# Perceiver block: x loaded in order of use, both pairs normalised before the folds, four slots and row-wise ends in the output projections

## The chip, the cores and the metric

One core of a Trainium2 chip runs the whole block. The metric is the device time of one execution in microseconds, the median of the runs shown.

## The reference

The input x is 4 batch rows x 128 tokens x 1024, the context 4 x 2048 x 256; all is float32.

```python
x = x + xattn(layernorm(x), ctx)   # 16 heads, low-rank query and key maps, rotary context
x = x + attn(layernorm(x))         # 16 heads of 128, softmax over 128 tokens
x = x + ffn(layernorm(x))          # 1024 -> 4096 -> 1024, fp8 rounding emulated, relu squared

# the output projections of both attentions:
out = ctx_lat.reshape(b, s, H * K) @ Wo.T
out = jnp.einsum('bsf,fh->bsh', values, w_o)
```

## The kernel before

Every engine has its own program, and they meet by semaphores; the order on each engine is written out by hand. Products of float32 accuracy are three products of split operands, high times high, high times low and low times high (`product`, L66 to L68). ScalarE makes a high part by copying to the rounded type, VectorE or GpSimd the low part by subtracting it. Blocks end with a barrier, so the stages follow one another.

**Opening, `query_projection`.** `layer_norm` takes the batch rows in two pairs: statistics (L121), variance, a square root on ScalarE (L145), two normalised rows (L136). `turning` transposes a pair in eight slices on TensorE (L172) through four banks (4 to 7): ScalarE copies the high part (L180), VectorE subtracts the low part (L186), and that frees the bank. For each of eight pairs of heads TensorE multiplies two latent maps (`mixes`, L333), folds the mix into the query map (`folds`, L347), applies it to the turned x (`queries`) and absorbs the key map (`absorbed`). For the first pair of heads the queries are taken for one pair of batch rows after the other. SyncE loads all of it; loads of pair p from 2 on wait until the buffers of p - 2 are read. GpSimd rotates the context (`rotate`) once the cosine, sine and context loads have landed; cross-attention's first transposes of the context (L650) need the result.

**Cross-attention** follows, 64 steps of batch row and head. The change doesn't touch it.

**The middle, `middle`.** First comes the cross output projection (`output_projection`, instance `cross_out`): 16 heads, each a weight of 128 x 1024 (staged in `w`, split into `w_hi` and `w_lo`) and a source of 128 x 512 (`s_hi`, `s_lo`), two slots of each. Per head TensorE adds four row tiles of six products of 512 columns into all eight banks, bank 2t and 2t + 1 for batch row t. `weight_hi` waits until TensorE has finished the head that used the slot. The last two heads are interleaved so that the batch rows are complete one after the other. VectorE adds each row to x (L1100) and normalises for self-attention (`n2`); TensorE turns a pair of rows and multiplies it by head 0's query, key and value weights (`first_projections`), then the second pair. In `self_attention` ScalarE also scales, and VectorE rounds, the second MLP weight in 32 tiles (`scale_tile`, `round_tile`), stored by SyncE. ScalarE's order at this place, L1561 to L1567: pair 0's root and slices, the weights of the next projection, a first scaled tile, pair 1's root and slices. `following`, the self output projection, uses the same slots and ends like the first, then `n3` normalises for the MLP.

**`mlp`** begins with transposes of the normalised x (L1669). The change doesn't touch it.

## Time and profile before

| What | Value |
| --- | --- |
| Median of 3 runs | 1747.45 us (1745.46 to 1749.23) |
| The profiled execution | 1741.61 us |
| Its span | 1739.3 us |
| Mean granted clock of TensorE | 0.98 |
| TensorE busy | 1633.4 us, 94% |
| VectorE, ScalarE, GpSimd busy | 63%, 47%, 21% |

The span is what the trace covers; the 2.3 us between it and the execution's time lie around it. Matmuls are pipelined, so the busy times of neighbours overlap and a busy TensorE isn't one at its peak.

### The profile page before, as it was taken

To read this page: it belongs to the slowest core of one execution; us is meant where nothing else is said; L and a number is where in the kernel's file an instruction comes from. 1 tells how busy PE (TensorE), PEld (TensorE's weight loads), DVE (VectorE), ACT (ScalarE), POOL (GpSimd) and SP (SyncE) were. 2 spreads that over 40 slices of the span, in tenths; PEclk is the share of its full clock that TensorE was granted. 3 is DMA by queue.
4 is the path that set the end of the run, shared out by engine and by line. 5 is a ranking of instruction groups with operands and counts; after the bars stand their busy time and mean duration, and the time that the engine had idled before them with its cause. 6 is when DMAs were issued, how large, how long until landed. Compare 5 with 4: busy or idle time off the path is not lost. (4 is left out here: it accounts for less than half of the span.)

```text
span 1739.3 us, 27421 instructions
## 1 busy us (share of the span) xinstructions
PE 1633.4 (94%) x9463; PEld 1362.1 (78%) x9474; DVE 1094.4 (63%) x1587; ACT 817.5 (47%) x1618; POOL 358.8 (21%) x182
## 2 busy tenths in 40 slices
PE   6998999998999989999899998998999999996988
PEld 5886899887989878988799995787788888784433
DVE  5226666666666687666776761347757676447887
ACT  2224444453444555566566563235555565323453
POOL 2305300026000071000200001344434443241000
PEclk9999999999999999999999999999999999998999
DMA  8523222222222131111111112342535444221443
GB/s 320 191 72 134 72 76 88 77 74 96 84 84 72 48 115 52 56 60 48 43 66 60 54 43 67 133 145 100 178 148 203 156 164 162 73 96 61 145 121 121
DMA packets 58596, 180.91 MB, mean 104 GB/s; under 512 B 6464, under 2 KB 7616, under 8 KB 57792
## 3 DMA queue, kind: packets, MB, share of 16 engines
q1 hardware_dynamic: 58560, 180.45, 29.8%
q8 instruction: 21, 0.34, 0.1%
q14 instruction: 15, 0.12, 0.0%
HBM read 161.55 MB, written 18.87 MB: 104 GB/s over the span
## 5 line engine op out<-in xcount | busy, mean ns | idle before, releaser
L66 PE MATMUL bank<-xa_kn,xa_pt_hi 128*128 128x256 f32 x1024 | 293.0, 286 | 14.4 <-DVE xa_pt_lo L854 13.4
L67 PE MATMUL bank<-xa_kn,xa_pt_hi 128*128 128x256 f32 x1024 | 291.7, 285 | 0.0
L68 PE MATMUL bank<-xa_kn,xa_pt_lo 128*128 128x256 f32 x1024 | 291.6, 285 | 0.0
L854 DVE TENSOR_TENSOR xa_pt_lo<-bank,xa_pt_hi 128x512 fp32r<-128x512 f32 x256 | 170.6, 687 | 132.0 <-ACT xa_pt_hi L749 132.0
L794 ACT ACTIVATE xa_probs<-bank,xa_neg_max 128x512 f32<-128x512 f32 x256 | 172.6, 687 | 119.7 <-DVE xa_neg_max L868 119.7
L749 ACT CAST xa_pt_hi<-bank 128x512 fp32r<-128x512 f32 x256 | 143.9, 588 | 177.4 <-PE bank L662 177.4
L66 PE MATMUL bank<-xa_kt_hi,xa_qs_hi 128*128 128x512 f32 x512 | 220.3, 430 | 7.2 <-DVE xa_kt_lo L840 3.6
L849 DVE TENSOR_REDUCE xa_cmax<-bank 128x1 f32<-128x512 f32 x256 | 176.2, 690 | 69.6 <-PE bank L68 57.0
L66 PEld LDWEIGHTS bank<-xa_kn,xa_pt_hi 128*128 128x128 f32 x1024 | 198.3, 194 | 19.3 <-DVE xa_pt_lo L854 9.5
L68 PE MATMUL bank<-xa_kt_hi,xa_qs_lo 128*128 128x512 f32 x512 | 203.5, 398 | 0.0
L67 PE MATMUL bank<-xa_kt_lo,xa_qs_hi 128*128 128x512 f32 x512 | 202.6, 396 | 0.0
L67 PEld LDWEIGHTS bank<-xa_kn,xa_pt_hi 128*128 128x128 f32 x1024 | 198.3, 194 | 2.2
L68 PEld LDWEIGHTS bank<-xa_kn,xa_pt_lo 128*128 128x128 f32 x1024 | 198.3, 194 | 0.0
L630 POOL TENSOR_TENSOR xa_kn<-rope_kv,xa_kn 128x1024 fp32r<-128x1024 f32 x16 | 42.2, 2672 | 624.3 <-ACT xa_kn L745 623.7
L66 PE MATMUL bank<-xt_hi,sa_w_hi 128*128 128x512 f32 (+1 forms) x408 | 164.1, 402 | 3.5 <-DVE heads L1461 2.0
L662 PE MATMUL bank<-ident,xa_probs 128*128 128x128 f32 x1024 | 145.3, 275 | 14.1 <-DVE xa_pt_lo L854 7.4
L1280 POOL TENSOR_TENSOR sa_w_lo<-sa_w,sa_w_hi 128x1024 fp32r<-128x1024 f32 x48 | 122.3, 2551 | 162.6 <-ACT sa_w_hi L1364 162.6
L68 PE MATMUL bank<-xt_hi,sa_w_lo 128*128 128x512 f32 (+1 forms) x408 | 155.2, 380 | 0.0
L67 PE MATMUL bank<-xt_lo,sa_w_hi 128*128 128x512 f32 (+1 forms) x408 | 155.0, 380 | 0.0
L1071 POOL TENSOR_TENSOR op_w_lo<-op_w,op_w_hi 128x1024 fp32r<-128x1024 f32 x32 | 76.6, 2395 | 358.0 <-ACT op_w_hi L1049 358.0
L662 PEld LDWEIGHTS bank<-ident,xa_probs 128*128 128x128 f32 x1024 | 121.8, 142 | 34.5 <-issue 14.3
L1084 DVE TENSOR_TENSOR op_s_lo<-heads,op_s_hi 128x512 fp32r<-128x512 f32 x32 | 68.7, 2153 | 106.7 <-ACT op_s_hi L1053 106.7
(159 smaller groups left out, 3021.2 us busy)
## 6 DMA issues: line engine op xcount, KB each, us to landing
xa_w_tile<-in_ffn SPq DMA_DIRECT2D x96, 512.0 KB, 3.2
sa_w<-in_wqkv SPq DMA_DIRECT2D x48, 512.0 KB, 5.0
sa_f_raw<-in_ffn SPq DMA_DIRECT2D x32, 512.0 KB, 4.3
ml_w<-ffn SPq DMA_DIRECT2D x64, 256.0 KB, 2.7
qp_wlat<-in_wlat SPq DMA_DIRECT2D x16, 576.0 KB, 5.7
qp_wq<-in_wq SPq DMA_DIRECT2D x16, 512.0 KB, 4.8
rope_kv<-in_ctx SPq DMA_DIRECT2D x4, 2048.0 KB, 8.1
ffn<-xa_rounded SPq DMA_DIRECT2D x32, 256.0 KB, 2.0
```

The source lines that it names most:

```text
L66: pe.matmul(out, w_hi, m_hi, start=first, stop=False)
L67: pe.matmul(out, w_hi, m_lo, start=False, stop=False)
L68: return pe.matmul(out, w_lo, m_hi, start=False, stop=last)
L630: pool.tensor_tensor(kn[:, rows, DC:2 * DC], rope.kv[:, rows, :], kn[:, rows, 0:DC].bitcast(F32), ALU.subtract)\
L662: mm = pe.transpose(t_bank[c % 2][:, i * P:(i + 1) * P], probs[:, col:col + P], mem.ident[:, :])
L749: act.copy(pt_hi[:, c * QT:(c + 1) * QT, :], t_bank[c % 2][:, :].rearrange("p (t s) -> p t s", s=S)).then_inc(pt_hi_ready, 1)
L794: act.activation(probs[:, c * W:(c + 1) * W], s_bank[c][:, :], ACT.Exp, bias=neg_max[u][:, 0:1], scale=1.0, accum_out=csum[u][:, c:c + 1])\
L849: dve.tensor_reduce(cmax[:, c:c + 1], s_bank[c][:, :], AX_X, ALU.max).then_inc(chunk_max, 1)
L854: dve.tensor_tensor(pt_lo[:, rows, :], t_bank[c % 2][:, :].rearrange("p (t s) -> p t s", s=S), pt_hi[:, rows, :].bitcast(F32), ALU.subtrac ...
L1071: pool.tensor_tensor(w_lo[u][:, :], w[u][:, :], w_hi[u][:, :].bitcast(F32), ALU.subtract).then_inc(w_lo_ready, 1)
L1084: dve.tensor_tensor(s_lo[u][:, :], source(h), s_hi[u][:, :].bitcast(F32), ALU.subtract).then_inc(s_lo_ready, 1)
L1280: pool.tensor_tensor(w_lo[i][:, :], w[i][:, :], w_hi[i][:, :].bitcast(F32), ALU.subtract)\
```

## The change

In the opening, x rows 2 and 3 are loaded ahead of the first query map, and the third set of maps ahead of the rotary tables and the context. Both pairs of rows are normalised before the first mix is copied; TensorE turns all eight slices of a pair together, pair 0 before the folds and pair 1 after them, and takes the queries of all rows in one set. ScalarE and VectorE follow that order.

The output projections have four slots for split weights and sources; the staging `w` keeps two. Slots 2 and 3 lie in memory that self-attention uses for the tiles to be rounded, so those loads wait for the end of the cross projection, and the self projection's slots 2 and 3 wait for the last rounded tile. The last four heads are added row by row. In the cross projection the eight slices of pair 0 are turned between the last row's heads, through banks 0 to 3. ScalarE takes pair 1's root and slices ahead of the next projection's weights and the first scaled tile. The helper `layer_norm` is divided into `row` and `normalise`.

```diff
@@ -109,17 +109,28 @@
...
+    def row(dve, b, row_ready):
+        row_ready(b)
+        for s in range(2):
+            ins = dve.bn_stats(stats[:, b, s, :], x[:, b, s * W:(s + 1) * W])
+        if b % 2 == 0:
+            return
+        links[b // 2] = linker(dve, step[b // 2])
+        links[b // 2](ins)
     def vector(dve, g, row_ready):
-        link = linker(dve, step[g])
+        for b in (2 * g, 2 * g + 1):
+            row(dve, b, row_ready)
+        normalise(dve, g)
+    def normalise(dve, g):
+        link = links[g]
         rows, pair = (2 * g, 2 * g + 1), slice(2 * g, 2 * g + 2)
-        for b in rows:
-            row_ready(b)
-            for s in range(2):
-                ins = dve.bn_stats(stats[:, b, s, :], x[:, b, s * W:(s + 1) * W])
-        link(ins)
...
@@ -168,6 +179,8 @@
...
         if c >= len(banks[g]):
             pe.wait_ge(lo_ready, g * DT + c - len(banks[g]) + 1)
+        elif g >= 1 and banks[g] is banks[g - 1]:
+            pe.wait_ge(lo_ready, g * DT)
...
@@ -300,17 +313,18 @@
...
                 latent_maps(0)
-                query_map(0)
                 for b in range(2, B):
                     sp.dma_start(x[:, b, :], x_dram[b, :, :]).then_inc(x_in[b], 16)
+                query_map(0)
                 key_map(0)
-                latent_maps(1)
-                query_map(1)
-                key_map(1)
+                for p in (1, 2):
+                    latent_maps(p)
+                    query_map(p)
+                    key_map(p)
                 sp.dma_start(rope.cos[:, :, :], tables[0]).then_inc(rope.tab_in, 16)
                 sp.dma_start(rope.sin[:, :, :], tables[1]).then_inc(rope.tab_in, 16)
                 sp.dma_start(rope.kv[:, :, :], ctx_dram[0, :, :, :]).then_inc(rope.kv_in, 16)
-                for p in range(2, NP):
+                for p in range(3, NP):
...
@@ -349,20 +363,16 @@
...
-                def queries(p, pair=None):
+                def queries(p):
                     pe.wait_ge(fold_lo_ready, FB * p + FB)
                     if p >= 1:
                         pe.wait_ge(q_lo_ready, p)
                     for c in range(DT):
-                        tokens = slice(0, T)
-                        if pair is not None:
-                            pe.wait_ge(turn.lo_ready, pair * DT + c + 1)
-                            tokens = turn.place(pair, c)[1]
-                        mm = product(pe, q_bank[:, tokens], fold_hi[:, c, :], fold_lo[:, c, :],
-                                     xt_hi[:, c, tokens], xt_lo[:, c, tokens], c == 0, c == DT - 1)
-                        if pair is not None and c + 4 < DT:
-                            turn.slice_(pe, pair, c + 4)
+                        if p == 0:
+                            pe.wait_ge(turn.lo_ready, DT + c + 1)
+                        mm = product(pe, q_bank[:, :], fold_hi[:, c, :], fold_lo[:, c, :],
+                                     xt_hi[:, c, :], xt_lo[:, c, :], c == 0, c == DT - 1)
                     return mm
...
@@ -385,13 +395,12 @@
...
-                for c in range(4):
+                for c in range(DT):
                     turn.slice_(pe, 0, c)
                 folds(0)
-                queries(0, 0)
-                for c in range(4):
+                for c in range(DT):
                     turn.slice_(pe, 1, c)
-                queries(0, 1).then_inc(q_summed, 1)
+                queries(0).then_inc(q_summed, 1)
...
@@ -429,9 +438,9 @@
...
                 norm.scalar(act, 0)
+                norm.scalar(act, 1)
+                turn.scalar(act, 0)
                 fold_out(0)
-                turn.scalar(act, 0)
-                norm.scalar(act, 1)
                 turn.scalar(act, 1)
...
@@ -477,10 +486,10 @@
...
                 norm.vector(dve, 0, lambda b: dve.wait_ge(x_in[b], 16))
+                norm.vector(dve, 1, lambda b: dve.wait_ge(x_in[b], 16))
                 mix_out(0)
+                turn.vector(dve, 0)
                 fold_out(0)
-                turn.vector(dve, 0)
-                norm.vector(dve, 1, lambda b: dve.wait_ge(x_in[b], 16))
                 turn.vector(dve, 1)
...
@@ -1002,22 +1011,39 @@
...
+def more_slots(mem, slots):
...
+    with ExitStack() as shared:
+        def several(name, shape):
+            return [shared.enter_context(mem.nc.sbuf_tensor(f"op_{name}{u}", shape, F32R)) for u in (2, 3)]
+        slots.w_hi += several("w_hi", [P, D])
+        slots.w_lo += several("w_lo", [P, D])
+        slots.s += several("s", [P, 2, T])
...
@@ -1029,68 +1055,80 @@
...
     def sync(sp):
-        with sp.Fori(1, H // 2) as j:
-            for u in range(2):
-                load(sp, 2 * j + u, u, False)
-    def weight_hi(act, h, u, j, first):
-        act.wait_ge(w_in[u], 16 * j + 16)
-        if not first:
-            act.wait_ge(summed, h - 1)
+        for u in range(2, NS):
+            load(sp, u, u, False)
+        with sp.Fori(1, H // NS) as j:
+            for u in range(NS):
+                load(sp, NS * j + u, u, False)
+    def weight_hi(act, h, u, j):
+        act.wait_ge(w_in[u % 2], 32 * j + 16 * (u // 2) + 16)
+        if type(j) is not int:
+            act.wait_ge(summed, h - NS + 1)
+        elif u >= 2:
+            more_free(act)
         elif earlier is not None:
             act.wait_ge(earlier.rows_summed, B)
-        act.copy(w_hi[u][:, :], w[u][:, :]).then_inc(w_hi_ready, 1)
+        act.copy(w_hi[u][:, :], w[u % 2][:, :]).then_inc(w_hi_ready, 1)
...
     def scalar(act):
-        with act.Fori(1, H // 2) as j:
-            for u in range(2):
-                weight_hi(act, 2 * j + u, u, j, False)
-                source_hi(act, 2 * j + u, u)
+        for u in range(2, NS):
+            weight_hi(act, u, u, 0)
+            source_hi(act, u, u)
+        with act.Fori(1, H // NS) as j:
+            for u in range(NS):
+                weight_hi(act, NS * j + u, u, j)
+                source_hi(act, NS * j + u, u)
...
@@ -1118,25 +1156,44 @@
...
-    def tensor(pe):
...
+    def head_tiles(pe, h, u):
+        pe.wait_ge(w_lo_ready, h + 1)
+        pe.wait_ge(s_lo_ready, h + 1)
         for t in range(B):
-            if t == B - 1:
-                tile(pe, t, 0, False, False)
-            tile(pe, t, 1, False, True).then_inc(rows_summed, 1)
+            mm = tile(pe, t, u, False, False)
+        mm.then_inc(summed, 1)
+    def last_tiles(pe, t, heads):
+        for u in heads:
+            pe.wait_ge(w_lo_ready, H - NS + u + 1)
+            pe.wait_ge(s_lo_ready, H - NS + u + 1)
+            mm = tile(pe, t, u, False, u == NS - 1)
+        if u == NS - 1:
+            mm.then_inc(rows_summed, 1)
+    def tensor(pe, turn):
+        for u in range(2, NS):
+            head_tiles(pe, u, u)
+        with pe.Fori(1, H // NS - 1) as j:
+            for u in range(NS):
+                head_tiles(pe, NS * j + u, u)
+        last_tiles(pe, 0, (0, 1, 2))
+        last_tiles(pe, 1, (0, 1))
+        last_tiles(pe, 0, (3,))
+        last_tiles(pe, 1, (2, 3))
+        last_tiles(pe, 2, range(NS))
+        if turn is not None:
+            for c in range(DT // 2):
+                turn.slice_(pe, 0, c)
+        last_tiles(pe, 3, (0, 1))
+        if turn is not None:
+            for c in range(DT // 2, DT):
+                turn.slice_(pe, 0, c)
+        last_tiles(pe, 3, (2, 3))
...
@@ -1202,13 +1259,14 @@
...
+    more_slots(mem, slots)
+    f_raw, f_scaled, f_lift = [several(2, n, [P, D]) for n in ("f_raw", "f_scaled", "f_lift")]
...
@@ -1261,9 +1319,10 @@
...
             load_weight(0, i)
+        following.sync_first(sp)
+        sp.wait_ge(earlier.rows_summed, B)
         for u in range(2):
             load_tile(u, u)
-        following.sync_first(sp)
         for i in range(3):
             sp.wait_ge(w_lo_ready, i + 1)
             load_weight(1, i)
@@ -1291,15 +1350,15 @@
...
-                ahead = len(turn.banks[g])
-                for c in range(ahead):
+                ahead = len(turn.banks[g]) if g > 0 else DT
+                for c in range(ahead if g > 0 else 0):
                     turn.slice_(pe, g, c)
                 for i in range(3):
                     pe.wait_ge(w_lo_ready, i + 1)
                     for c in range(DT):
                         cols, tokens = slice(c * P, (c + 1) * P), turn.place(g, c)[1]
                         if i == 0:
-                            pe.wait_ge(turn.lo_ready, g * DT + c + 1)
+                            pe.wait_ge(turn.lo_ready, g * DT + c + 1 if g > 0 else DT)
...
@@ -1492,7 +1551,12 @@
...
+    def tiles_rounded(act):
+        act.wait_ge(f_ready, FT)
...
@@ -1507,15 +1571,16 @@
...
-        turn_banks = [mem.bank[2:4], mem.bank[5:8]]
+        turn_banks = [mem.bank[0:4], mem.bank[5:8]]
...
@@ -1561,10 +1626,8 @@
                 for g in range(PAIRS):
                     n2.scalar(act, g)
                     turn.scalar(act, g)
-                    if g == 0:
-                        self_out.scalar_weights(act)
-                        attention.scalar_second(act)
+                self_out.scalar_weights(act)
+                attention.scalar_second(act)
                 attention.scalar(act)
...
@@ -1584,9 +1647,15 @@
...
-                for g in range(PAIRS):
-                    n2.vector(dve, g, first_row_added)
-                    turn.vector(dve, g)
+                for b in range(2):
+                    n2.row(dve, b, first_row_added)
+                n2.normalise(dve, 0)
+                turn.vector(dve, 0, range(DT // 2))
+                n2.row(dve, 2, first_row_added)
+                turn.vector(dve, 0, range(DT // 2, DT))
+                n2.row(dve, 3, first_row_added)
+                n2.normalise(dve, 1)
+                turn.vector(dve, 1)
                 attention.vector(dve)
...
```

## Rows read from the trace of the kernel before

**Rows 1.** TensorE's busy time, from the page's first part.
```profile
PE 1633.4 (94%) x9463; PEld 1362.1 (78%) x9474; DVE 1094.4 (63%) x1587; ACT 817.5 (47%) x1618; POOL 358.8 (21%) x182
```

**Rows 2.** Waits of TensorE, 0 to 110 us: in total, times, longest.
```profile
PE bank L172 <- DVE heads L136: 5.1, 1, 5.1
```

**Rows 3.** The same, 1085 to 1250 us.
```profile
PE bank L66 <- DVE op_s_lo L1084: 1.9, 2, 1.7
```

**Rows 4.** The same, 1460 to 1620 us.
```profile
PE bank L66 <- DVE op_s_lo L1084: 1.7, 2, 1.5
```

**Rows 5.** Timeline of the opening: start, busy us, engine, line [idle before <-releaser].
```profile
4.06 1.37 SPq L305 DMA_DIRECT2D heads<-in_x  x2
...
16.43 4.21 PE L347 MATMUL bank<-qp_mix,qp_wq 128*128 128x64 f32 x32
...
25.79 2.46 DVE L121 BATCH_NORM_STATS2 n_stats<-heads 128x6 f32<-128x512 f32 x4
...
30.10 1.53 DVE L136 TENSOR_SCALAR heads<-heads,n_moments,n_rstd 128x1024 f32<-128x1024 f32 x2
...
32.82 1.71 DVE L186 TENSOR_TENSOR xt_lo<-bank,xt_hi 128x256 fp32r<-128x256 f32 x4 [1.19 <-ACT xt_hi L180]
...
38.07 0.59 ACT L423 CAST qp_q_hi<-bank 128x512 fp32r<-128x512 f32 x1 [0.86 <-PE bank L68]
...
54.02 3.68 PE L347 MATMUL bank<-qp_mix,qp_wq 128*128 128x64 f32 x32
```

**Rows 6.** Timeline of TensorE, 1170 to 1235 us.
```profile
1184.98 1.08 PE L172 MATMUL bank<-ident,heads 128*128 128x128 f32 x4 [3.30 <-DVE heads L136]
...
1202.59 0.88 PE L172 MATMUL bank<-ident,heads 128*128 128x128 f32 x6 [2.14 <-DVE heads L136]
...
1214.00 1.05 PE L1347 MATMUL bank<-sa_k,sa_q 128*128 128x128 f32 x8
...
1229.52 0.47 PE L66 MATMUL bank<-xt_hi,sa_w_hi 128*128 128x512 f32 x1 [2.00 <-DVE heads L1461]
```

**Rows 7.** Windows: length, busy (count) of PE, PEld, DVE, ACT, POOL, granted clock, DMA, GB/s.
```profile
1185.00:1190.00 5.00, 4.42 (x19) 3.78 (x19) 1.70 (x4) 1.49 (x4) 0.00 (x0) 0.50 0.00 0
1200.00:1205.00 5.00, 2.29 (x18) 1.88 (x18) 3.44 (x10) 1.03 (x4) 0.00 (x0) 1.00 0.04 15
```

**Rows 8.** Timeline, end of the self projection.
```profile
1588.80 1.27 DVE L1100 TENSOR_TENSOR heads<-bank,heads 128x512 f32<-128x512 f32 x2
...
1595.10 5.04 PE L1669 MATMUL bank<-ident,heads 128*128 128x128 f32 x32 [11.82 <-PEq L1522]
```

**Rows 9.** Timeline of GpSimd, late in the cross projection.
```profile
1166.00 2.39 POOL L1071 TENSOR_TENSOR op_w_lo<-op_w,op_w_hi 128x1024 fp32r<-128x1024 f32 x1 [3.01 <-ACT op_w_hi L1049]
```

**Rows 10.** DMA issues of x rows 2 and 3: KB each, median us to landing.
```profile
heads<-in_x SPq DMA_DIRECT2D x2, 512.0 KB, 9.6
```

**Rows 11.** Window of the opening (columns as above).
```profile
8.00:12.00 4.00, 2.45 (x12) 2.45 (x12) 1.92 (x5) 0.00 (x0) 0.00 (x0) 1.00 1.03 419
```

**Rows 12.** Timeline: end of the first rotation, and its first user.
```profile
59.82 1.27 POOL L239 TENSOR_TENSOR rope_kv<-rope_kv,rope_tmp 128x512 f32<-128x512 f32 x1
...
136.37 3.69 PE L650 MATMUL bank<-ident,rope_kv 128*128 128x128 f32 x32 [1.05 <-PEq L276]
```

**Rows 13.** Timeline of ScalarE at the join.
```profile
1193.56 2.00 ACT L1049 CAST op_w_hi<-op_w 128x1024 fp32r<-128x1024 f32 x2
...
1196.51 1.14 ACT L1377 ACTIVATE sa_f_lift<-sa_f_raw,w_inv 128x1024 f32<-128x1024 f32 x1
...
1207.61 1.28 ACT L1439 ACT_TABLE_LOAD   x1
...
1212.53 0.57 ACT L1402 COPY sa_k<-bank 128x512 f32<-128x512 f32 x1
```

**Rows 14.** Timeline of ScalarE, self projection, first reuse of a slot.
```profile
1502.14 1.05 ACT L1049 CAST op_w_hi<-op_w 128x1024 fp32r<-128x1024 f32 x1 [3.12 <-PE bank L68]
```

**Rows 15.** The same, cross projection.
```profile
1100.51 1.05 ACT L1049 CAST op_w_hi<-op_w 128x1024 fp32r<-128x1024 f32 x1 [8.72 <-DMA op_w<-in_wo]
```

78 lines of the change are left out of this document (37 added, 41 removed).

## The prediction, made before the changed kernel ran

> **What bounds the kernel now.** The busy line comes first [rows 1]: TensorE is busy 94% of the span, so a change that touches none of its products pays only where TensorE stands still or runs at the lower clock. The waits of TensorE at the start [rows 2] and around both output projections [rows 3, 4] show where. The timelines of those stretches then give the durations. The reader is to see four places.
>
> First, in the opening stage TensorE has nothing for 5.1 us while VectorE normalises the second pair of batch rows [rows 2]: the statistics of rows 2 and 3 begin only at 25.79 [rows 5], behind VectorE's fold and turning work for the first pair, though they need only x. Second, at the join of the cross output projection and self-attention TensorE stops for 3.30 and for 2.14 us [rows 6], one normalisation each, and after the first stop its granted clock is 0.50, the 1.2 GHz level [rows 7]. Third, each projection waits once for a split source [rows 3, 4]. Fourth, the MLP's first transposes wait 11.82 us after the self output projection [rows 8]. Elsewhere around the change TensorE is fed: a head of a projection, 24 products of 512 columns, takes 5.4 us, GpSimd's period of 2.39 plus 3.01 [rows 9].
>
> **Part 1, the opening stage.** Putting x rows 2 and 3 ahead of the query map moves them past two loads of 512 KB. They were issued at 4.06 [rows 5] and took a median of 9.6 us [rows 10], so the later one lands at about 4.6 + 9.6 = 14.2. At the 419 GB/s of that time [rows 11], 1 MB less ahead is 2.5 us: landed at 11.7. VectorE now waits for them before the copy of the mix, and everything of VectorE stands behind that wait. From the last load: one row's statistics, half of 2.46, then from 28.25 (25.79 + 2.46) to 31.63 (30.10 + 1.53) to the normalised rows, 3.4 [rows 5]. 11.7 + 1.2 + 3.4 = 16.3; I take 17.0 with the copy of the mix. Only then can it free the banks of the first four turned slices (four low halves take 1.71 at ScalarE's pace, rows 5), so TensorE, which now turns all eight slices first, begins the folds at about 19.3, not 16.43. That is a loss of 2.9. The folds end at 19.3 + 3.7 = 23.0 at the later groups' 3.68 [rows 5]; the first group had 4.21. Its second half is split by 24.4 (a copy like the query's 0.59 and a subtraction of like size); four low halves of pair 1 reach 26.1; the last transposes end at about 26.3. The queries of pair 0 and pair 1 are now one set of 24 products of 512 columns, 5.4 to 5.6: end at 31.9. Before, the query copy started at 38.07 [rows 5]. Gain 6.1 us.
>
> Bounds: if x lands as late as before, each us of it is a us of TensorE, so 2.5 less; if the folds run at the low clock throughout, 3.7 less. Nothing removes the second normalisation from TensorE's way more than this, so upwards I allow 0.5. Range 0 to 6.6.
>
> The moved loads: SyncE now waits for the second map's key split before it issues the rotary tables and the context, some 20 us later than before. The rotation on GpSimd ended at 61.1 (59.82 + 1.27) and its user is TensorE's L650 at 136.37 [rows 12], so 75 us cover it; without that cover each us would count. The third map's loads come forward and the fourth's queue behind 4 MB, 10 us at the rate above, but its maps are used two groups later, and a group holds the 5.4 of queries and the 3.68 of folds: 18 us. I cost both at nothing.
>
> **Part 2, the join.** The last four heads now run row by row: batch row 0 is complete after six of the sixteen row tiles, row 1 after eight, row 2 after twelve. A tile is 5.4/4 = 1.36. So after row 1 VectorE has 4 x 1.36 = 5.4 us of TensorE's row 2 before the first transposes; its need from the last sum to the normalised pair is an add of 1.27 [rows 8], statistics of 1.23 and 3.4, with the hand-overs some 6.3. TensorE waits some 0.9 us. Sixteen transposes (six take 0.88, rows 6; about 2) now lie inside the projection, between row 3's heads, and 0.25 of a stall goes. End of projection: 1181.68 (1184.98 - 3.30) + 0.9 + 2.0 - 0.2 = 1184.4. The three projections of pair 0 then follow without a break: 72 products of 256 columns are 36 of 512, 8.3 us. Pair 1 is ready by 1184.4 + 6.3 = 1190.7, before 1192.7, and its transposes start at 1192.7, not 1202.59 [rows 6]. That would be 9.9 us.
>
> SyncE now waits for the cross projection's last row before it loads the first tiles to be rounded, because slots 3 and 4 share their memory, and the second head's weights are behind it in its queue. Issued from 1184.7, they are wanted by ScalarE from about 1199.8; even x's 9.6 us would land in time, so they cost nothing while ScalarE keeps to the order below.
>
> Not all of it arrives. ScalarE did the next projection's weights and the first scaled tile between the pairs, 1193.56 to 1197.65 (1196.51 + 1.14), in a gap; now these 4.1 us stand between pair 1's last turned slice and the Exp table [rows 13]. Pair 1's slices end 5.0 after its first transpose (1207.61 - 1202.59), at 1197.7; plus 4.1; plus from the table load to the end of the key copy, 1212.53 + 0.57 - 1207.61 = 5.5 [rows 13]. Keys are ready at 1207.3, not 1213.1: 5.8 us earlier. The scores wait for them; TensorE's projections of pair 1 would end at 1192.7 + (1214.00 - 1202.59) = 1204.1 [rows 6], so 3.2 us of idle are new. Behind the key copy the chain over VectorE's second rounded tile, the maxima, the exponentials and the values is as before, and before it was this chain that ended last: TensorE waited 2.00 for the values at 1229.52 [rows 6]. So that point moves by 5.8, and low clock after the new idle is swallowed by the same wait. I take 5.8. Bounds: 10 if ScalarE's queue gave way, 2 if low clock (half speed for as long as the 5 us of rows 7, 2.5 us) and VectorE's blocked roundings outlast the wait.
>
> ScalarE's table load is 1.28 in the row [rows 13], and the 5.5 above holds whatever follows it. The Trainium skill (ScalarE: Activation LUTs, What ACT_TABLE_LOAD costs) has about 2.66 us for each change of set, drain included. By the row the join gives 5.8, by that figure 1.4 less, 4.4; I go by the row.
>
> **Part 3, four slots.** In a steady loop the preparation of a head was already hidden, so slots 3 and 4 pay at the first reuse only. In the self projection ScalarE waited 3.12 us for TensorE to free a slot [rows 14]; the new slots need only the rounded tiles, finished by then, so the preparation starts 3.1 earlier and the waits of 1.7 [rows 4] go: gain 1.7. In the cross projection the same copy waited 8.72 for its DMA [rows 15], which no slot brings forward: 1.7 of the 1.9 [rows 3] stay. If the DMA were as late in the self projection too, part 3 is worth 0.
>
> **Part 4, the end of the self projection.** It shares the row order. TensorE ended at 1595.10 - 11.82 = 1583.28, and VectorE had four rows to add and normalise from the first sum on. Now rows 0 to 2 are done within the last four heads and only row 3 is left: from its add to the MLP's first transposes, 1595.10 - 1588.80 = 6.3 [rows 8], plus 0.1. The gap of 11.82 becomes 6.4: gain 5.4. This is the surest term: 5 to 5.6.
>
> **Sum.** 6.1 + 5.8 + 1.7 + 5.4 = 19.0 us. The profiled execution took 1741.6 and would take 1722.6. It lay 5.8 below the median of 1747.45, so against the median I say 1728.
>
> **The rivals.** (a) VectorE's wait for x ahead of the mix costs more: x lands late, or the folds run at the low clock. Part 1 gives 2 to 3: 1731. For it: the DMA engines are full there, share 1.03 [rows 11]. Against: the loads only swap. (b) ScalarE's queue does not bind at the scores: the join gives 10: 1724. Against it stand 4.1 us of ScalarE work that are plainly in line. (c) The join's idle lets the clock fall and VectorE's roundings slip: it gives 2: 1732. For it: 3.30 of idle was followed by 0.50, 2.14 by 1.00 [rows 7]. (d) The stalls reappear one after another in cross-attention or self-attention, and nothing measurable is left: within 3.5 us of 1747. Against it: TensorE is the bound in both. (e) Slower: TensorE's clock stays low in self-attention's first heads after the new idle. Each us at 1.2 GHz loses 0.5; it would need 38 us of it to use up 19.0, and 45 to be 0.2% slower, 1751. The low stretch of rows 7 is 5 us, so little speaks for it.
>
> **How the numbers follow.** Forecast 0.56 (its own range 1724 to 1731), (a) 0.16, (b) 0.08, (c) 0.11, (d) 0.05, (e) 0.04. From 1722 to 1737 holds the forecast, (a), (b), (c) and most pairs of them. About 0.2%, 3.5 us, is what a measurement of this kernel can tell from no change: faster 0.91, same 0.05, slower 0.04.
>
> **What would show it.** Right: the query copy near 32 instead of 38; TensorE's folds of the first group later, near 19; the first rotation on GpSimd near 41; no wait of TensorE between pairs at the join, but a new one of about 3 us before the first scores with ScalarE's key copy as the releaser; no wait on the split source in the self projection, yet still about 1.7 in the cross one; some 6.4 us before the MLP's transposes. Wrong: folds after 22, a key copy that ends less than 4 us earlier than before, a wait for a rotary table, or a last row whose sum comes late because a weight of the last four heads was not split in time.

## The result and the profile after

| | before | after |
|---|---|---|
| median of the runs shown with the result, us | 1746.45 (1741.67 to 1749.23, 4 runs) | 1723.35 (1722.87 to 1725.41, 4 runs) |
| the profiled execution, us | 1741.61 | 1722.87 |
| its span and mean granted clock | 1739.3, 0.980 | 1721.1, 0.984 |

The ratio is 0.9873 [0.9849, 0.9897]: faster by 1.0 to 1.5%. The forecast was 1728 in 1722 to 1737. Profile against profile the span falls by 18.2 us, where the sum said 19.0; the medians differ by 23.1, and the experiments have to say why these are two numbers.

The busy line of the page, for [rows 1], hardly moves: the same work, less standing still.

```profile
PE 1630.8 (95%) x9450; PEld 1357.6 (79%) x9450; DVE 1096.0 (64%) x1587; ACT 817.2 (47%) x1618; POOL 359.3 (21%) x182
```

TensorE's waits in the changed kernel (total, times, longest), first 0 to 110 us, for [rows 2]: the 5.1 us for the second normalisation is gone, and 1.6 for split transposes is in its place.

```profile
PE bank L347 <- DMA qp_wlat<-in_wlat: 9.8, 1, 9.8
PE bank L185 <- DVE xt_lo L199: 1.6, 2, 0.9
```

The timeline of that opening, for [rows 5]. The last two x rows are waited for until 11.0, normalised at 15.43 + 1.54 = 17.0, the folds begin at 18.83, and the query copy is at 31.20 instead of 38.07: 6.9 us earlier.

```profile
11.02 2.56 DVE L120 BATCH_NORM_STATS2 n_stats<-heads 128x6 f32<-128x512 f32 x4 [0.79 <-DMA heads<-in_x]
15.43 1.54 DVE L147 TENSOR_SCALAR heads<-heads,n_moments,n_rstd 128x1024 f32<-128x1024 f32 x2
18.83 3.68 PE L361 MATMUL bank<-qp_mix,qp_wq 128*128 128x64 f32 x32
31.20 0.59 ACT L432 CAST qp_q_hi<-bank 128x512 fp32r<-128x512 f32 x1 [4.81 <-PE bank L68]
```

GpSimd's rotation and its user, for [rows 12]: the rotation now waits for the context until 40.29, and the transposes that need it come at 129.51, 6.9 earlier like everything else; the cover held.

```profile
40.29 1.16 POOL L243 TENSOR_TENSOR rope_tmp<-rope_kv,rope_sin 128x512 f32<-128x512 f32 x1 [39.84 <-DMA rope_kv<-in_ctx]
129.51 3.68 PE L659 MATMUL bank<-ident,rope_kv 128*128 128x128 f32 x32 [1.05 <-PEq L289]
```

TensorE's waits at the join, 1070 to 1250 us, for [rows 3, 6]: the 3.30 and 2.14 for the two normalisations have shrunk to 0.6; the key copy now costs 2.8, the probabilities 1.4 instead of 0.3; the values still cost 2.0, a split source 1.5.

```profile
PE bank L1406 <- ACT sa_k L1461: 2.8, 1, 2.8
PE bank L66 <- DVE heads L1520: 2.0, 1, 2.0
PE bank L66 <- DVE op_s L1120: 1.5, 1, 1.5
PE bank L1379 <- DVE sa_probs L1535: 1.4, 1, 1.4
...
PE bank L185 <- DVE heads L147: 0.6, 1, 0.6
```

ScalarE there, for [rows 13]: the last turned slice, the four operations that used to lie in the gap, the table load, the key copy.

```profile
1188.11 0.37 ACT L193 CAST xt_hi<-bank 128x256 fp32r<-128x256 f32 x1 [0.20 <-PE bank L185]
1188.38 2.00 ACT L1079 CAST op_w_hi<-op_w 128x1024 fp32r<-128x1024 f32 x2
1190.28 1.15 ACT L1434 ACTIVATE sa_f_scaled<-sa_f_raw,w_inv 128x1024 f32<-128x1024 f32 x1
1191.33 1.14 ACT L1436 ACTIVATE sa_f_lift<-sa_f_raw,w_inv 128x1024 f32<-128x1024 f32 x1
1192.48 1.28 ACT L1498 ACT_TABLE_LOAD   x1
...
1197.39 0.57 ACT L1461 COPY sa_k<-bank 128x512 f32<-128x512 f32 x1
```

And the end of the self projection, for [rows 4, 8, 14]: ScalarE's copy into a free slot waits for nobody, no wait for a split source is left in that stretch, and the MLP's transposes wait 6.36 instead of 11.82.

```profile
1574.28 6.44 PE L1738 MATMUL bank<-ident,heads 128*128 128x128 f32 x32 [6.36 <-PEq L1587]
```

The gain as a running account, profile before against profile after, at marks that both have:

| mark | before | after | gain so far |
|---|---|---|---|
| query copy | 38.07 | 31.20 | 6.9 |
| first product of the cross projection | 1091.85 | 1083.21 | 8.6 |
| first key copy of self-attention | 1212.53 | 1197.39 | 15.1 |
| head 0's values, VectorE | 1228.69 | 1215.37 | 13.3 |
| end of the self projection | 1583.28 | 1567.92 | 15.4 |
| MLP's first transposes | 1595.10 | 1574.28 | 20.8 |
| span | 1739.3 | 1721.1 | 18.2 |

Two steps in it belong to no edit: 1.7 won between the query copy and the cross projection, and 2.6 lost behind the start of the transposes, of which 1.4 is the transposes themselves (6.44 instead of 5.04 us). Both stretches differ as much from profile to profile whatever the edit: over all the kernels of this document the first takes 1050.3 to 1054.9 us, the second, to the end of the span, 143.9 to 147.2. The two edited stretches gain 6.9 and 12.2 (20.8 - 8.6), together 19.1.

### The profile page after: what moved, and what is told of

The parts are those of the page before. It is cut to its first block and busy times, and to the rows that moved or that the text cites. A ratio compares the mean times of both kernels' runs of the same rounds, so it can differ in the third digit from the quotient of the medians.

```text
span 1721.1 us, 27267 instructions
## 1 busy us (share of the span) xinstructions
PE 1630.8 (95%) x9450; PEld 1357.6 (79%) x9450; DVE 1096.0 (64%) x1587; ACT 817.2 (47%) x1618; POOL 359.3 (21%) x182
## 5 line engine op out<-in xcount | busy, mean ns | idle before, releaser
L66 PEld LDWEIGHTS bank<-xa_kn,xa_pt_hi 128*128 128x128 f32 x1024 | 198.0, 193 | 19.3 <-DVE xa_pt_lo L863 9.6
L1120 DVE TENSOR_TENSOR op_s<-heads,op_s 128x512 fp32r<-128x512 f32 x32 | 70.4, 2211 | 83.2 <-ACT op_s L1083 83.2
```

Source lines behind the costliest of these rows:

```text
L66: pe.matmul(out, w_hi, m_hi, start=first, stop=False)
L1120: dve.tensor_tensor(s[u][:, 1, :], source(h), s[u][:, 0, :].bitcast(F32), ALU.subtract).then_inc(s_lo_ready, 1)
```

## The experiments

Each median stands beside runs of the kernel before on the same chip: 1745.25 (25 runs) for the opening alone, the opening undone, the slots and ScalarE's weights; 1747.34 (18) for the row order, x and the two with the tables; 1744.90 (17) for TensorE kept busy and the maxima; 1749.37 (11) for the changed kernel again.

### The opening alone

The kernel before with the edits of the opening stage only: x rows 2 and 3 ahead of the query map, three stages of maps ahead of the tables, both pairs normalised and turned first, one pass of queries.

```diff
-                query_map(0)
                 for b in range(2, B):
                     sp.dma_start(x[:, b, :], x_dram[b, :, :]).then_inc(x_in[b], 16)
+                query_map(0)
...
-                queries(0, 0)
...
-                queries(0, 1).then_inc(q_summed, 1)
+                queries(0).then_inc(q_summed, 1)
...
```

> The kernel before with the opening's part of the change alone. My account (the second normalisation is out of TensorE's way, x swaps with the query map): the query copy at 31.2 instead of 38.1, the first transposes of the context at 129.5 instead of 136.4, all later stages as before; 6.9 us less than before, about 1739.5. Rival (the later rotary tables and the third map's loads take it back further on): the transposes of the context come less than 3 us earlier, or a wait for the rotated context appears.

Measured: 1739.25 (1735.88 to 1741.57, 10 runs), ratio 0.9960 [0.9942, 0.9979]: 6 to 7 us faster. The time is as expected, the opening in its profile is not.

```profile
19.15 6.93 PE L350 MATMUL bank<-qp_mix,qp_wq 128*128 128x64 f32 x32
...
35.11 0.59 ACT L421 CAST qp_q_hi<-bank 128x512 fp32r<-128x512 f32 x1 [4.77 <-PE bank L68]
```

The folds take 6.93 instead of 3.68, 217 ns a product instead of 115, and the query copy is at 35.1. So the case of the prediction's bound, folds at the low pace throughout, does occur, and yet the median gains the full term. The kernel before must pay for something of the kind too.

### The opening undone

The changed kernel with the opening of before; slots, row order and join stay.

```diff
-                queries(0).then_inc(q_summed, 1)
+                queries(0, 0)
...
+                queries(0, 1).then_inc(q_summed, 1)
...
```

> The changed kernel with the opening as it was. If the parts add up, it is 6.9 us slower than the changed kernel, about 1730, with the transposes of the context at 136.4, and from there on each stage as in the changed kernel: a wait of 2.8 us before the first scores, 6.4 us before the MLP's transposes. If the parts lean on one another, it differs from that by more than 2 us in a stage outside the opening.

Measured: 1733.70 (1730.06 to 1742.94, 10 runs), ratio 0.9933 [0.9906, 0.9960], so the rest of the change is worth 11.5 us. The executions fall into two groups, five at 1730 to 1731 and five at 1736 to 1743; the profiled one is of the second. The first group is where the sum of the parts puts it. The opening of the second shows what the old order pays when the folds are slow. VectorE's normalisation of the second pair:

```profile
31.55 2.46 DVE L120 BATCH_NORM_STATS2 n_stats<-heads 128x6 f32<-128x512 f32 x4
...
35.07 1.64 DVE L142 TENSOR_TENSOR n_newton<-n_rstd 128x2 f32<-128x2 f32 x1
...
39.31 3.28 DVE L147 TENSOR_SCALAR heads<-heads,n_moments,n_rstd 128x1024 f32<-128x1024 f32 x2
```

GpSimd's rotation at that time, and TensorE's wait:

```profile
34.57 2.12 POOL L248 TENSOR_TENSOR rope_kv<-rope_kv,rope_cos 128x1024 f32<-128x1024 f32 x1
```
```profile
42.64 1.97 PE L185 MATMUL bank<-ident,heads 128*128 128x128 f32 x8 [10.34 <-DVE heads L147]
```

The statistics begin at 31.55, not 25.79 [rows 5], because the first maps landed later in this execution (TensorE's first product is at 10.98, not 9.55) and its folds took 6.93 instead of 4.21; so the normalisation runs beside the rotation, which starts at 32.2. A step on two columns takes 1.64 us, and the two rows take 3.28 instead of 1.53. From the start of the statistics to the normalised rows it is 11.0 us (39.31 + 3.28 - 31.55) instead of 5.8, and TensorE waits 10.34 instead of 5.15. The small step that begins at 35.07 ends at 36.71, GpSimd's operation that began before it at 36.69. The Trainium skill (SBUF — State Buffer, Who interferes with whom) says that VectorE and GpSimd share a pair of SBUF ports, that an operation of VectorE with two SBUF inputs contends with a reading operation of GpSimd, and that the one that comes second is blocked until the first is done. The two ends agree with it. For the two rows themselves, 3.28 instead of 1.53, the trace shows the overlap, and the cause is inferred from it.

### The slots alone

The kernel before with four slots for sources and split weights; old opening, old row order, old join.

```diff
-    slots.s_hi, slots.s_lo = two("s_hi", [P, T], F32R), two("s_lo", [P, T], F32R)
+    slots.s = several(2, "s", [P, 2, T], F32R)
...
+        slots.w_hi += several("w_hi", [P, D])
+        slots.w_lo += several("w_lo", [P, D])
+        slots.s += several("s", [P, 2, T])
```

> The kernel before with four slots, but the old order at the ends of both projections and at the join, also on ScalarE and VectorE (the loads of the tiles to be rounded still wait for the end of the cross projection). My account: the waits for a split source go in the self projection (1.7 us) and stay at 1.5 in the cross one, where the weight's DMA is late; 2 us less than before, about 1744.5. Rival (slots let the preparation run ahead and are what pays): over 5 us less.

Measured: 1741.18 (1737.91 to 1753.96, 10 runs), ratio 0.9991 [0.9961, 1.0021]: not to be told from no change by time. In the profile the stretch from the first product of the cross projection (1090.9) to the MLP's transposes (1592.2) is 501.3 us against 503.3 before: 2.0, beside the 1.7 of the prediction. The stretch alone would not show it, as it takes 502.9, 505.5 and 506.7 in the three other profiles whose middle is the old one. The waits do: the 1.7 on the split source is gone from the self projection, and of the cross projection's 1.9 a wait of 1.5 stays, as foreseen.

### The old row order at the end of the self projection

```diff
+        if turn is None:
+            for h in range(H - NS, H - 2):
+                head_tiles(pe, h, h % NS)
...
+            for t in range(B - 1):
+                tile(pe, t, NS - 2, False, False)
...
+            for t in range(B):
+                if t == B - 1:
+                    tile(pe, t, NS - 2, False, False)
+                tile(pe, t, NS - 1, False, True).then_inc(rows_summed, 1)
+            return
```

> The changed kernel with the old order of the last rows at the end of the self projection alone (all five row tiles of head 14, then all of head 15; the four slots stay). Theory (the last tile's normalisation by VectorE, GpSimd and ScalarE hangs on the last row sum, and the new order makes the first rows end earlier): the wait before the MLP's first transposes goes from 6.4 us back to about 11.8, the kernel is 5.4 us slower than the changed one, 1728.7. Rival (the gain came from the slots, or the MLP's start is bound by its own loads): the wait stays near 6.4 and the time within 1.5 us of 1723.4.

Measured: 1733.27 (1729.30 to 1733.87, 5 runs), ratio 0.9911 [0.9879, 0.9942]. In its profile the wait is back to the length of before.

```profile
PE bank L1752 <- PEq L1601: 11.8, 1, 11.8
```

11.8 against 6.36: 5.4 us, as said. The median lies 6.4 above the later median of the changed kernel (1726.87, below) and 9.9 above the first one; the wait was right and the number that it was added to was not.

### x behind the query map again

```diff
-                for b in range(2, B):
-                    sp.dma_start(x[:, b, :], x_dram[b, :, :]).then_inc(x_in[b], 16)
                 query_map(0)
+                for b in range(2, B):
+                    sp.dma_start(x[:, b, :], x_dram[b, :, :]).then_inc(x_in[b], 16)
```

> The changed kernel with the last two token tiles loaded behind the first two weight tiles of the query map, as before. Theory (the single pass of queries needs both normalised pairs, so the load order carries part of the opening's gain): both pairs are normalised 2.5 to 3 us later and the query copy is at 33.7 to 34.2 us in an execution whose folds take 3.7 us (37.5 to 38 where they take 6.9), the kernel 2.5 to 3 us slower than the changed one. Rival (the folds wait for the query map, which is then earlier, and the transposes of the second pair hide behind them): the query copy stays near 31.2 and the time within 1 us.

Measured: 1729.75 (1726.60 to 1731.65, 4 runs), ratio 0.9893 [0.9854, 0.9932]. The folds start at 22.08 instead of 18.83:

```profile
22.08 4.51 PE L361 MATMUL bank<-qp_mix,qp_wq 128*128 128x64 f32 x32
...
35.27 0.58 ACT L432 CAST qp_q_hi<-bank 128x512 fp32r<-128x512 f32 x1 [4.81 <-PE bank L68]
```

The query copy is 4.1 later than in the first profile of the changed kernel, 0.8 of it the slower folds: 3.3 for the load order, beside 2.5 to 3 expected, and the median lies 2.9 above the later one of the changed kernel, though the two ratios (0.9893 and 0.9864) are within each other's intervals. By the profiles the order of the loads thus carries about half of the 6.9.

### The rotation out of the way, in the kernel before

```diff
-                latent_maps(1)
-                query_map(1)
-                key_map(1)
+                for p in (1, 2):
+                    latent_maps(p)
+                    query_map(p)
+                    key_map(p)
                 sp.dma_start(rope.cos[:, :, :], tables[0]).then_inc(rope.tab_in, 16)
...
```

> The kernel before, with one thing changed: the third stage of maps is loaded ahead of the rotary tables and the context rows, so that GpSimd's rotation starts near 40 us instead of 32. Theory (the old opening normalises the second pair at 26 to 32 us, just ahead of the rotation; where TensorE's first products run at half pace the normalisation is late, meets the rotation and is stretched, which costs some 10 us more): with the rotation away from it no execution lies above 1749, the median falls from about 1745 to 1742 to 1744, and the profile shows the second pair's rows taking 1.5 us whatever the pace. Rival (the spread of the kernel before comes from elsewhere, TensorE's pace or the loads): the executions still reach from 1741 to 1754 and the median is within 1.5 us of the one before.

Measured: 1743.24 (1738.67 to 1753.91, 12 runs), ratio 0.9983 [0.9957, 1.0008]. The expectation misses: four of twelve executions lie above 1749. The collision is thus not the whole of the spread. The profiled execution can't tell more: its rotation starts at 53.24 and the second pair's rows take 1.54, but its folds took 4.09, so its normalisation was not late. A second number of each run helps: the mean granted clock. (1 - clock) x span is taken here as the time that a lower clock cost; it is a reckoning, as idle time at the lower clock costs nothing, and the clock's last digit leaves 0.9 us open either way. With it taken off, the rest of the kernel before has two heaps over the 18 runs of this comparison, twelve at 1705.0 to 1707.6 and six at 1711.8 to 1715.9. With the rotation late they are 1705.5 to 1707.8 (seven runs) and 1709.1 to 1711.7 (five). The upper heap comes down by 3 to 4 us, the lower stays. If the upper heap is the executions with the collision, it costs about that (5.2 in the one profile above) in a third of them all. That the rest of the upper heap, some 4 us, is the folds' slow pace, which the record of the clock leaves out (below), fits its size, but no profile of such an execution shows it.

### The tables early, in the changed kernel

The reverse edit in the changed kernel: cos, sin and the context ahead of the third stage, so the rotation starts at 31.99.

```diff
-                for p in (1, 2):
-                    latent_maps(p)
-                    query_map(p)
-                    key_map(p)
+                latent_maps(1)
+                query_map(1)
+                key_map(1)
                 sp.dma_start(rope.cos[:, :, :], tables[0]).then_inc(rope.tab_in, 16)
...
```

> The changed kernel with the rotary tables and the context rows loaded ahead of the third stage of maps, as before, so that the rotation starts near 32 us again. Theory (normalising both pairs at the start is what takes the collision away, as it ends by 17 us): the rotation at 32 meets no normalisation; the time stays within 1.5 us of the changed kernel's 1723.4 and its executions within 5 us of each other. Rival (the later rotation protects the opening's splits on VectorE, which go on to 38 us): the second pair's and the query's splits are stretched, and the kernel is 3 to 10 us slower or spreads as the one before.

Measured: 1726.00 (1723.99 to 1730.41, 4 runs), ratio 0.9880 [0.9840, 0.9919]; 2.6 above the number it was held against, 0.9 below the later median of the changed kernel. Its folds too took 6.93, and its second pair is normalised by 18.0, so a rotation at 32 meets no normalisation. What takes the collision away in the changed kernel is the early normalisation; the later rotation adds nothing that shows.

### TensorE kept busy while it waits for its first maps

GpSimd first fills the tile `stirrer` with ones.

```diff
...
+                pe.wait_ge(stirrer_ready, 1)
+                for _ in range(20):
+                    pe.matmul(q_bank[:, 0:P], stirrer[:, :], stirrer[:, :], start=True, stop=True)
                 mixes(0)
```

In the kernel before:

> The kernel before with twenty products on a tile of ones put on TensorE from about 1 us, while it waits for the first latent maps (nothing reads them). Theory (the spread of the kernel before, 1741 to 1758, comes from TensorE's pace in the opening, as TensorE is idle until 9.5 us and the folds then take 3.7 us or 6.9): the folds take 3.7 in the profile, the first mixing products about 2.8 instead of 5.4, the query copy is at 36 to 38 us, and no execution lies above 1745; the median is 1736 to 1741. Rival (the pace is set by something else, or the spread comes from later stages): the folds still take 6.9 in some profile, or they take 3.7 and the executions reach to 1750 and beyond all the same.

Measured: 1747.88 (1738.44 to 1755.34, 12 runs), ratio 1.0019 [0.9994, 1.0043]. The products run as the theory said, the time does not:

```profile
9.77 2.89 PE L335 MATMUL bank<-qp_wlat 128*128 128x64 f32 x24 [1.51 <-DMA qp_wlat<-in_wlat]
...
13.38 3.68 PE L349 MATMUL bank<-qp_mix,qp_wq 128*128 128x64 f32 x32
...
29.23 1.97 PE L172 MATMUL bank<-ident,heads 128*128 128x128 f32 x8 [4.81 <-DVE heads L136]
```

The first 24 products take 2.89 instead of 5.38 us and the folds 3.68, yet the wait for the normalisation is still 4.81 and five executions lie above 1754. So keeping TensorE busy ahead of its first maps does not take the spread away. That the pace of the folds has no part in it is not shown: the profiled execution was a shorter one (1743.52), and no profile shows the folds of the five. What goes with the spread is the runs' clock: 0.980 in the shortest and 0.970 to 0.972 in the five longest. Taking the lower clock's time off as above, all twelve are left with 1701.7 to 1706.0. In which stretches the five lose it stays open.

In the changed kernel:

> The changed kernel with the same twenty products. Theory (the pace of the opening is TensorE's, and the changed kernel's opening hangs on the folds in the slow case alone): the folds take 3.7 us in the profile, the query copy is at 30 to 31.5 us, and the median falls by 0 to 4 us, to 1719 to 1723, with the slowest execution nearer to the median. Rival (the transposes and splits bind, not the pace): the query copy stays at 31 and the time within 1 us. If the twenty products end later than the first maps land, the first products are late by up to 1 us.

Measured: 1727.46 (1724.30 to 1730.31, 6 runs), ratio 0.9897 [0.9875, 0.9919]: no gain. The profile shows what came of it. TensorE, sooner through with its first products, waits 4.03 us for the splits instead of 0.75, and the folds behind that wait take 6.93:

```profile
17.74 1.97 PE L185 MATMUL bank<-ident,heads 128*128 128x128 f32 x8 [4.03 <-DVE xt_lo L199]
19.50 6.93 PE L363 MATMUL bank<-qp_mix,qp_wq 128*128 128x64 f32 x32
```

And here the record shows the clock. Windows of this kernel (length, busy of PE, PEld, DVE, ACT, POOL, granted clock, DMA share, GB/s):

```profile
20.00:24.00 4.00, 4.00 (x21) 4.00 (x21) 0.90 (x3) 0.70 (x2) 0.00 (x0) 0.50 0.72 283
```

The same window of the changed kernel in a later profile (the last experiment), whose folds also take 6.93:

```profile
20.00:24.00 4.00, 4.00 (x20) 4.00 (x21) 0.80 (x2) 0.58 (x1) 0.00 (x0) 1.00 0.66 262
```

About twenty products in 4 us in both, but 0.50 in one column and 1.00 in the other. Busy DMA engines are not what slows the folds: in the kernel before with the twenty products the folds took 3.68 us beside a DMA share of 1.04. So by these rows the clock column is not to be trusted ahead of its first fall in an execution; the duration of a known product is. The Trainium skill (TensorE: Matmul & The Clock Gate, Seeing it yourself) warns that the recorded clock events have been seen to be unreliable; these two rows agree.

If the twenty products make the record complete from the start, these two kernels can be split. Their medians differ by 20.4. The lower clock's time, median of the runs, is 45.4 in the one and 37.1 in the other: 8.3. What is left is 1702.9 and 1690.9: 12.0. By this reckoning about three fifths of what the pair differs by is waits removed and the rest is less time at 1.2 GHz.

### ScalarE's weights in the gap again

```diff
-                for g in range(PAIRS):
-                    n2.scalar(act, g)
-                    turn.scalar(act, g)
+                n2.scalar(act, 0)
+                turn.scalar(act, 0)
+                n2.scalar(act, 1)
                 self_out.scalar_weights(act)
                 attention.scalar_second(act)
+                turn.scalar(act, 1)
```

> The changed kernel with the next projection's weights and the first scaled tile moved on ScalarE from behind pair 1's turned slices to ahead of them, still behind pair 1's square root, into ScalarE's idle time there. My account (ScalarE's queue holds up the first scores): the key copy comes 4.1 us earlier, the wait of 2.8 us before the scores is gone, and the values of head 0 come 3 to 4 us earlier; about 1720. Rival (VectorE's two rounded tiles bind the first head whatever ScalarE does): the scores come earlier, but the column sums and the values don't; within 1 us of the changed kernel.

Measured: 1722.23 (1721.03 to 1722.42, 4 runs), ratio 0.9862 [0.9820, 0.9904]. Its folds took 6.93 and its query copy is at 34.8, and still it is no slower. From the first product of the cross projection to the key copy it is 112.3 us instead of 114.2, to the maxima 118.3 instead of 123.5, to the column sums 124.6 instead of 128.3. So ScalarE's work was in line, as the prediction had it, and the wait of 2.8 is gone, but only 1.9 of the expected 4.1 us arrive at the key copy. Of the rest, 1.7 is lost at another place: with the weights split earlier, GpSimd's subtractions lie beside the normalisation of the second pair, whose two rows take 5.66 us instead of 1.54, and TensorE waits 1.73 for them.

```profile
1182.65 5.66 DVE L147 TENSOR_SCALAR heads<-heads,n_moments,n_rstd 128x1024 f32<-128x1024 f32 x2
```
```profile
1182.57 5.19 POOL L1104 TENSOR_TENSOR op_w_lo<-op_w,op_w_hi 128x1024 fp32r<-128x1024 f32 x2 [17.84 <-ACT op_w_hi L1079]
```

What is left behind the key copy, 9.3 us to the maxima in the changed kernel, is VectorE's. Its timeline there, again in the changed kernel, and under it GpSimd's:

```profile
1199.32 2.87 DVE L1242 TENSOR_SCALAR sa_f_lift<-sa_f_lift 128x1024 uint32<-128x1024 uint32 x1
1202.23 3.31 DVE L1245 SCALAR_TENSOR_TENSOR sa_f_scaled<-sa_f_lift,sa_f_scaled 128x1024 f32<-128x1024 f32 x1
1205.57 1.23 DVE L1247 SCALAR_TENSOR_TENSOR sa_f_out<-sa_f_lift,sa_f_scaled 128x1024 bf16<-128x1024 f32 x1
1206.72 0.68 DVE L1524 TENSOR_REDUCE sa_neg_max<-bank 128x4 f32<-128x512 f32 x1
```
```profile
1198.98 5.48 POOL L1339 TENSOR_TENSOR sa_w_lo<-sa_w,sa_w_hi 128x1024 fp32r<-128x1024 f32 x2 [0.67 <-ACT sa_w_hi L1423]
```

The scores are done at 1200.2 (1198.11 + 2.05); the maxima wait for the rounding of a second tile, whose two longer steps lie beside GpSimd's subtractions and take 2.87 and 3.31 where they take 0.68 and 1.23 elsewhere.

### The maxima ahead of the second rounded tile

The kernel of the last section, and on VectorE head 0's maxima, normalisation and values ahead of its second rounded tile.

```diff
+            if type(h) is int and h == 1:
+                round_tile(0, 1, True)
+                take_values(0)
+                round_tile(1, 0, False)
+                round_tile(1, 1, False)
+                return
             round_tile(h, 0, first)
-            if not first:
-                take_values(h - 1)
+            if first:
+                return
+            take_values(h - 1)
...
```

> The changed kernel with two edits at the join, both of queue order alone: ScalarE takes the weights' first parts and the second pair's square root ahead of the second pair's turned tiles (as already measured by itself, some 1 us better), and VectorE takes head 0's maxima and normalisation before its second rounded tile. Theory (the join now ends with VectorE: after head 0's scores it still rounds a tile, 5 to 7 us, before the maxima): from the first output-projection product to head 0's column sums copy 119 to 121 us instead of 128.3, the kernel 4 to 6 us faster than the changed one, 1717 to 1719.5. Rival (the rounded tile is due at once for the next head, so that what the maxima gain the second head loses): the column sums come earlier, but the last head's scores do not, and the time stays within 1.5 us of 1722.

Measured: 1719.09 (1718.08 to 1720.40, 5 runs), ratio 0.9852 [0.9829, 0.9875]: the lowest median of the kernels tried, though the ratio does not set it apart from the last section's 0.9862. The place where it was expected to show is wrong, though:

```profile
1201.65 0.69 DVE L1524 TENSOR_REDUCE sa_neg_max<-bank 128x4 f32<-128x512 f32 x1 [4.14 <-PE bank L1406]
```
```profile
1210.77 0.59 ACT L1446 COPY sa_cs<-bank 128x512 f32<-128x512 f32 x1 [2.07 <-PE bank L1379]
```

The maxima come 115.2 us after the first cross product instead of 118.3, now waiting for TensorE, but the column sums only at 124.3 instead of 124.6: TensorE has the next head's projections ahead of them. The gain is behind that: none of the waits of 2.8, 2.0 and 1.4 is left (the last section's edit had already removed the first and brought the last to 0.3), and the last product of high parts in the self projection starts 477.9 us after the first of the cross projection (483.9 in the changed kernel, 481.7 in the last section's).

### The changed kernel again

The changed kernel, with no edit.

> The changed kernel as it is, once more, to have more executions of it beside the experiments. Theory (it has two openings as the kernel before has: folds at 3.7 us with the query copy at 31, or at 6.9 with the copy at 35 to 36, and no collision in either): the executions lie in 1721 to 1728, the median is 1723 to 1727, and in a profile with folds at 6.9 the query copy is at 35 to 36. Rival (the four executions shown at first are the whole of it): all lie in 1722 to 1726 with the folds at 3.7.

Measured: 1726.87 (1723.11 to 1731.13, 6 runs), ratio 0.9864 [0.9825, 0.9902]. Two of the six lie above the 1728 expected. The profiled execution took 1730.16, and its opening is the other one:

```profile
19.03 6.93 PE L361 MATMUL bank<-qp_mix,qp_wq 128*128 128x64 f32 x32
...
35.78 0.58 ACT L432 CAST qp_q_hi<-bank 128x512 fp32r<-128x512 f32 x1 [5.41 <-PE bank L68]
```

So the changed kernel too has two openings, 4.6 us apart at the query copy. The old one has them 11.7 apart (49.8 against 38.1), 1.4 of it the later first maps of the one execution.

## Why the prediction was right, and where a step was off

**Part 1, 6.1 forecast.** In the two profiles shown first it is 6.9, and the dates on the way hold: x waited for until 11.0 (11.7 forecast), folds at 18.8 (19.3), query copy at 31.2 (31.9). The step that failed is "the folds take 3.7": of nine profiles with the new order on TensorE one has 3.68, one 4.51 and seven 6.93, with the query copy near 35 to 36. The bound "3.7 less" is thus the usual case, and rival (a)'s condition was met. Its price was reckoned against an opening that ends at 38; in the one profile where the old opening's folds are slow, it ended at 49.8. The opening gains some 3 us against the one and 14 against the other. The runs beside the opening alone fit these two at their ends: of the 25 of the kernel before, the seven shortest lie 2.0 to 3.4 above 1739.25, the median with the new opening, and the eight longest 10.5 to 14.7. The ten between lie 4.4 to 7.6 above, and which opening they had no profile shows. So the term came out at its size by luck, as a mixture that its working does not have.

**Part 2, 5.8 forecast.** The stretch from the first cross product to head 0's values shortened by 4.7 (13.3 - 8.6). The steps to the key copy held and were even conservative (6.5 earlier, a wait of 2.8 for 3.2 forecast, with ScalarE as its releaser). The step that failed is "the chain over VectorE's second rounded tile, the maxima, the exponentials and the values is as before": both rounded tiles now lie beside GpSimd's subtractions. The three steps of the first took 6.8 us instead of 3.1, those of the second 7.4 instead of 5.9, so the maxima start 9.3 us after the key copy instead of 6.0; the small step behind them took 0.17 instead of 1.66, and 1.8 was given back in all. This is rival (c)'s slip at a small part of its price. From the table load to the end of the key copy it is 5.5 again (1197.39 + 0.57 - 1192.48), and the row of the load 1.28. The Trainium skill (ScalarE: Activation LUTs, What ACT_TABLE_LOAD costs) makes its 2.66 us of 1.28 for the load and 1.38 for a drain; the row agrees with the first, and the gaps beside the load, at most 0.02 us, have no room for the second. The 1.4 less that the prediction works out from the figure would not have followed in any case, as the load stands in both kernels. Rival (b) is answered by the experiment on ScalarE's queue: the queue did bind.

**Part 3, 1.7 forecast.** With the slots alone the self projection's waits of 1.7 are gone and the cross projection's stayed, at 1.5; the stretch is 2.0 shorter, and the times cannot show it.

**Part 4, 5.4 forecast.** The wait went from 11.82 to 6.36, 5.5 less, and back to 11.8 when the order alone is undone.

**The sum and the reference.** The sum of 19.0 stands against 18.2 by the spans and 19.1 in the two edited stretches. That it fits so closely is in part luck: part 1 gained 0.8 more than forecast and part 2 gave 1.1 less. Against the median the forecast of 1728 carried the 5.8 us over by which the profiled execution lay below it, as if a median had to keep that distance. The measured medians are 1723.35 and 1726.87. They fell by 22 to 23 us. The experiments point to two reasons beyond the sum, neither of them measured by itself: the kernel before has executions with the collided opening, and it spends more time at 1.2 GHz (a mean clock of 0.980 against 0.984 in the two profiles). No term stood for either. Why the same kernel takes the one or the other opening, and where its longest executions lose the recorded clock, stays open.

## What to carry to other kernels

A saving counted in a profile of a good execution can be too low where the edit also removes the condition for bad ones: look at the spread and the mean clock of the runs, and ask what each stage does when the stage ahead is late. When an engine's queue is put in a new order, reckon the operations that it will now run beside, not only those that it will run behind. And check the clock by the duration of a product that the profile has elsewhere at a known pace.

## What was not expected of the hardware

- A granted clock of 1.00 in the first 30 us of an execution stands beside products of 217 ns and of 115 ns alike (6.93 and 3.68 us for the same 32); in the one profile where a fall is recorded just ahead of the folds, 6.93 and 0.50 stand together.
- Keeping TensorE busy from 1 us makes its first 24 products take 2.9 us instead of 5.4 and shows no gain in the changed kernel: in its profile the wait behind them grows from 0.75 to 4.03 us, and the folds after it run at 1.2 GHz.
- Operations of VectorE on two columns, 0.16 us alone, took up to 1.64 beside GpSimd's rotation; two rows of 1024 columns went from 1.53 to 3.28 there, and to 5.66 beside GpSimd's weight subtractions.
